# Projections of the second attention block in quarters between its steps

## The chip, the cores and the metric

The kernel runs on one core of a Trainium2 chip. The core has five engines with an instruction queue each, which meet only at semaphores: TensorE (PE; its weight loads are listed apart as PEld), VectorE (DVE), ScalarE (ACT), GpSimd (POOL) and SyncE (SP, here only for transfers). Matmul results land in PSUM and have to be copied out by DVE or ACT. The metric is the device time of one launch in microseconds: 8117.06 before, the median of three runs (8109.08 to 8117.98).

## The reference, cut to what matters

Two transformer blocks run over 64 sequences of 144 tokens with 192 features, in fp32. The change is in the attention of the second block (12 heads of 64 features, the diagonal of the scores masked out):

```python
qkv = x @ W_qkv                                   # x: (64, 144, 192), W_qkv: (192, 3*768)
q, k, v = (to_heads(t) for t in jnp.split(qkv, 3, axis=-1))
dots = jnp.einsum('bhid,bhjd->bhij', q, k) * scale[None, :, None, None]
dots = jnp.where(diag[None, None], -jnp.inf, dots)
out = jnp.einsum('bhij,bhjd->bhid', jax.nn.softmax(dots, axis=-1), v)
return out.transpose(0, 2, 1, 3).reshape(b, n, h * d) @ W_out + b_out
```

Ahead of it stand the patch embedding, the first attention (its heads are mixed before and after the softmax) and a mixture of eight experts; behind it a third attention, a router and a feed-forward stage. None of these is edited.

## The kernel before, in words

After a short prologue that embeds the patches, a hardware loop runs 16 times; each turn takes a group of four sequences (576 tokens) through all stages. Every engine has its own program, written out by hand; the order of the instructions in it is the order of the work on that engine. Nothing is scheduled by a planner.

PSUM is divided into four slots of two banks each. `psum_units()` lists every use of a slot ("unit") in the order in which PE fills them, and a unit's place in this list, modulo 4, is its slot. `begin(key)` on PE waits until the slot's previous unit (four places earlier in the list) was emptied, and further until the units that it reads were. The last matmul of a unit raises `psum_filled`; the instruction on DVE or ACT that reads it last raises `psum_emptied` of that slot. So the list decides both the order on PE and which earlier copy a unit waits for.

The attention of the second block works on head pairs (`hp`, six of them) and, within a pair, on the four sequences of the group: 24 steps `s`, and three more to drain. In the text, S, T, O and Q, K, V stand for these units:

- **Q1, K1, V1** of a head pair, 288 columns twice for queries and keys (L1441), 8 tiles of 72 tokens for the values (L1436). DVE scales Q out of PSUM (L1042) and copies both halves of V (L1046), ACT copies K (L694). Q, K and V have two SBUF buffers each, used by turns of the pairs.
- **S1(s)**, the scores of two heads of one sequence: four matmuls (L1398), each followed by two small bf16 ones that add the mask (L1402). DVE takes the negated maxima (L1034), then ACT runs four exponentials with row sums (L398), which empties the slot. DVE forms the reciprocals (L1054) and multiplies (L1056).
- **T1(s-2)**, in step s: eight transposes of the probabilities (L1412), copied out by ACT in even steps and by DVE in odd ones.
- **O1(s-3)**, in step s: four matmuls, probabilities times values (L1422), copied out by DVE in even steps and by ACT in odd ones.

PE's step is S, T, O. At every fourth step the three projections of the pair that starts there stand ahead of S, in one block. In the first pair this block is laced with the end of the layer norm: Q, K and V of tokens 0 to 287, then the transposes of the second half (`LN 2,1`, L1194), which wait for `ln_ready`, then Q, K and V of tokens 288 to 575. Behind the last O stand the output projection (`P1`, L1225) and the layer norms of the last block.

Of the kernel before, what the change touches and what calls it, by code (L numbers as in the profile page):

```python
# [26 lines left out]
ALU = mybir.AluOpType  # L27
# [5 lines left out]
GB = 4  # L33
# [4 lines left out]
CH = 2 * TOK  # L38
# [23 lines left out]

def psum_units():
# [24 lines left out]
    u += [("LN", 2, 0), ("LN", 2, 1)]  # L88
    for s in range(STEPS + 3):
        if s % 4 == 0 and s < STEPS:  # L90
            u += [("Q1", s // 4), ("K1", s // 4), ("V1", s // 4)]
        if s < STEPS:
            u.append(("S1", s))
        if 2 <= s < STEPS + 2:
            u.append(("T1", s - 2))
        if s >= 3:
            u.append(("O1", s - 3))
    u += [("P1", 0), ("P1", 1), ("LN", 4, 0), ("LN", 4, 1)]
# [29 lines left out]
def program(nc, a, out):  # L128

    with ExitStack() as ctx:  # L130
# [545 lines left out]
        def _(act):  # L676
# [14 lines left out]
            with act.Fori(0, GROUPS) as g:  # L691
# [32 lines left out]
                chunk(("LN", 2, 1), 1)  # L724
                for s in range(STEPS + 3):
                    if s % 4 == 0 and s < STEPS:
                        hp = s // 4
                        copy(("K1", hp), k1[hp % 2].rearrange("p (c n) -> p c n", c=2), c288(("K1", hp), 128))
# [53 lines left out]
        def _(dve):  # L782
# [47 lines left out]
            with dve.Fori(0, GROUPS) as g:  # L830
# [206 lines left out]

                for s in range(STEPS + 3):
                    if s % 4 == 0 and s < STEPS:
                        hp = s // 4  # L1040
                        filled(dve, g, ("Q1", hp))
                        nc.vector.tensor_scalar(q1[hp % 2].rearrange("p (c n) -> p c n", c=2), c288(("Q1", hp), 128),  # L1042
                                                scale1[:, hp:hp + 1], None, ALU.mult).then_inc(to_empty(("Q1", hp)), 1)
                        filled(dve, g, ("V1", hp))
                        for c in range(2):
                            ins = nc.vector.tensor_copy(v1[hp % 2][:, 4 * c:4 * c + 4],  # L1046
                                                        slot(("V1", hp))[0:T72, c, :].rearrange("p (j a d) -> p j a d", j=4, a=2))
                        ins.then_inc(to_empty(("V1", hp)), 1)
# [112 lines left out]
        def _(pe):  # L1161
# [17 lines left out]
            with pe.Fori(0, GROUPS) as g:  # L1179
# [249 lines left out]

                def project1(name, hp, s, c):  # L1430

                    cols = slice(hp * 128, (hp + 1) * 128)
                    if name == "V1":
                        for t in range(4 * c, 4 * c + 4):
                            for hf in range(2):
                                ins = nc.tensor.matmul(s[0:T72, c, (t % 4) * 128:(t % 4 + 1) * 128],  # L1436
                                                       fm_x[:, hf, t * T72:(t + 1) * T72], qkv1_w[:, hf, 2, cols],
                                                       start=(hf == 0), stop=(hf == 1))
                    else:
                        for hf in range(2):  # L1440
                            ins = nc.tensor.matmul(s[0:128, c, 0:CH], qkv1_w[:, hf, 0 if name == "Q1" else 1, cols],  # L1441
                                                   fm_x[:, hf, c * CH:(c + 1) * CH], start=(hf == 0), stop=(hf == 1))
# [133 lines left out]
```

## Time and profile before

| | |
|---|---|
| median of three runs | 8117.06 us |
| the profiled execution: its time, its span | 8104.77 us, 8103.0 us |
| PE busy, PEld busy | 6518.8 us (80%), 5673.1 us (70%) |
| DVE busy | 3714.9 us (46%) |
| ACT busy | 2472.4 us (31%) |
| POOL busy | 1630.2 us (20%) |
| DMA, mean over the span | 14 GB/s |
| TensorE clock granted, mean | 0.859 |

The span is nearly all of the time. "Granted clock" is the share of TensorE's 2.4 GHz that was let through; it has two levels, 1.00 (2.4 GHz) and 0.50 (1.2 GHz), and the 0.859 is a mean over both. A busy share is an average over very different stages, so what a change in one stage is worth has to be read in that stage.

### The profile page before, as it was taken

The page shows a single profiled execution, that of the slowest core. Times are in us where ns is not written, and L with a number is a line of the kernel's source. Part 1 is how long each engine was busy: PE and PEld are TensorE (multiplying, and loading weights), DVE is VectorE, ACT ScalarE, POOL GpSimd, SP SyncE. Part 2 cuts the span into 40 slices and gives each one's busy share as a digit, 9 for nine tenths or more (in the row PEclk, how much of TensorE's full clock was granted, in tenths as well). Part 3 has the DMA queues.
Part 4 walks back from the last instruction along what each step waited for, and adds up shares of the span by engine and source line. Part 5 has one row for each costly group of instructions (what it writes and reads, how often), then busy time and mean ns, then how long its engine had stood idle before and what let it go on. Part 6 is the DMA issues. An engine that isn't in the chain of part 4 may idle for free.

```text
span 8103.0 us, 169953 instructions
## 1 busy us (share of the span) xinstructions
PE 6518.8 (80%) x66768; PEld 5673.1 (70%) x66768; DVE 3714.9 (46%) x8985; ACT 2472.4 (31%) x8912; POOL 1630.2 (20%) x1850
## 2 busy tenths in 40 slices
PE   6788887878878787887878878788787887878878
PEld 5677676776767677776767767777677676776767
DVE  3353553535435354353643535445354453544535
ACT  2132332324323142231422314224142241422413
POOL 3112121121212212022130211203112031121311
PEclk8788888888888898887988878899798897888978
DMA  4000000000000000000000000000000000000000
GB/s 108 21 8 16 7 9 20 8 18 4 8 21 8 21 1 11 18 8 21 2 18 11 8 21 2 18 11 8 21 1 19 10 8 21 1 21 8 8 21 3
DMA packets 118089, 117.27 MB, mean 14 GB/s; under 512 B 47292, under 2 KB 106530, under 8 KB 117132
## 3 DMA queue, kind: packets, MB, share of 16 engines
q1 hardware_dynamic: 99676, 61.22, 2.9%
q0 software_dynamic: 16016, 43.50, 1.9%
q8 instruction: 574, 9.40, 0.5%
q14 instruction: 287, 2.35, 0.1%
q10 hardware_dynamic: 1536, 0.79, 0.0%
HBM read 57.83 MB, written 40.82 MB: 12 GB/s over the span
## 4 chain that ended last, share of the span: by engine, by line
PE 46%; issue 36%; POOL 6%; DVE 6%; ACT 3%; DMA 2%; SPq 0%; DVEq 0%; POOLq 0%; ACTq 0%
PE ps L1214 7%; PE ps L1277 6%; PE ps L1365 6%; PE ps L1225 6%; PE ps L1302 5%; PE ps L1383 5%; PE ps L1249 3%; PE ps L1234 2%; POOL arena L646 2%; POOL expert_rows L638 2%; ACT arena L390 2%; PE ps L1194 1%; POOL rstd L591 1%; DVE arena L381 1%; PE ps L1272 1%
## 5 line engine op out<-in xcount | busy, mean ns | idle before, releaser
L694 ACT COPY arena<-ps 72x576 f32<-72x576 f32 (+5 forms) x624 | 336.3, 539 | 2462.2 <-PE ps L1194 1399.1
L390 ACT ACTIVATE arena<-ps,negmax 108x144 f32<-108x144 f32 x2048 | 750.9, 382 | 601.5 <-DVE negmax L934 601.5
L877 DVE COPY arena<-ps 72x576 f32<-72x576 f32 (+4 forms) x736 | 430.2, 585 | 914.2 <-PE ps L1383 327.3
L1194 PE MATMUL ps<-ident,arena 96*96 96x96 f32 x1344 | 215.9, 319 | 734.1 <-DVE arena L862 604.9
L591 POOL TENSOR_TENSOR rstd<-var_eps,minus_half 96x3 f32<-96x3 f32 x192 | 168.9, 880 | 2916.0 <-DVE var_eps L855 2875.7
L398 ACT ACTIVATE arena<-ps,negmax 72x144 f32<-72x144 f32 x1536 | 560.6, 376 | 535.6 <-DVE negmax L1034 534.7
L1194 PEld LDWEIGHTS ps<-ident,arena 96*96 96x96 f32 x1344 | 163.4, 165 | 788.2 <-DVE arena L862 463.7
L613 POOL TENSOR_TENSOR arena<-arena,mix_in 96x432 f32<-96x432 f32 x512 | 568.3, 1133 | 521.6 <-PE ps L1277 297.1
L1249 PE MATMUL ps<-arena 72*32 72x72 f32 x18432 | 506.7, 244 | 75.4 <-DVE arena L877 34.6
L1277 PE MATMUL ps<-arena 97*108 97x144 f32 (+1 forms) x4096 | 544.1, 285 | 14.5 <-ACT arena L694 14.5
L1249 PEld LDWEIGHTS ps<-arena 72*32 72x32 f32 x18432 | 447.7, 120 | 134.7 <-DVE arena L877 48.3
L934 DVE TENSOR_REDUCE negmax<-ps 108x4 f32<-108x576 f32 x512 | 384.7, 751 | 327.4 <-PE ps L1277 301.7
L1277 PEld LDWEIGHTS ps<-arena 97*108 97x108 f32 (+1 forms) x4096 | 511.2, 172 | 22.6 <-issue 22.1
L1441 PE MATMUL ps<-arena,qkv_w 96*128 96x288 f32 x1536 | 502.9, 490 | 29.8 <-DVE arena L877 18.2
L1365 PE MATMUL ps<-arena,moe_wi 96*128 96x180 f32 x3072 | 503.9, 322 | 0.0
L1365 PEld LDWEIGHTS ps<-arena,moe_wi 96*128 96x128 f32 x3072 | 476.3, 193 | 11.3
L1441 PEld LDWEIGHTS ps<-arena,qkv_w 96*128 96x128 f32 x1536 | 343.7, 231 | 160.8 <-issue 43.3
L1302 PE MATMUL ps<-mix_out,arena 109*72 109x108 f32 x4096 | 452.8, 266 | 0.0
L390 ACT ACTIVATION_READ_ACCUMULATOR arena<-ps,negmax 108x1 f32 x2048 | 423.8, 207 | 0.0
L1302 PEld LDWEIGHTS ps<-mix_out,arena 109*72 109x72 f32 x4096 | 410.4, 149 | 18.3 <-issue 3.2
L613 POOL TENSOR_TENSOR arena<-arena,own_head 96x216 f32<-96x216 f32 x512 | 284.7, 581 | 656.8 <-PE ps L1272 433.2
L942 DVE TENSOR_TENSOR arena<-arena,rinv 108x576 f32<-108x576 f32 x512 | 397.2, 776 | 21.6 <-DVE rinv L940 4.3
(225 smaller groups left out, 12164.4 us busy)
## 6 DMA issues: line engine op xcount, KB each, us to landing
arena<-expert_rows SPq DMA_DIRECT2D x48, 360.0 KB, 5.1
result_rows<-arena SPq DMA_DIRECT2D x128, 96.0 KB
h<-arena SPq DMA_DIRECT2D x16, 432.0 KB, 3.9
out<-h SPq DMA_DIRECT2D x16, 432.0 KB, 3.6
result_rows<-arena SPq DMA_DIRECT2D x256, 19.5 KB
moe_wi<-in_moe_wi POOLq DMA_DIRECT2D x8, 576.0 KB, 15.3
moe_wo<-in_moe_wo POOLq DMA_DIRECT2D x8, 576.0 KB, 16.7
arena<-in_x SPq DMA_DIRECT2D x32, 96.0 KB, 3.0
```

The lines of the kernel that those rows point to most:

```text
L390: ins = nc.scalar.activation(probs0[t % 3][0:RP, i, :], s[0:RP, i // 2, (i % 2) * TOK:(i % 2 + 1) * TOK], ACT.Exp, bias=negmax[t % 3][:, i ...
L398: ins = nc.scalar.activation(p12[s % 3][:, i // 2, i % 2, :], slot(("S1", s))[0:T72, i // 2, (i % 2) * TOK:(i % 2 + 1) * TOK], ACT.Exp, bi ...
L613: ins = nc.gpsimd.tensor_tensor(qg0[t % 3][0:HT, hf, 0:PN * n].rearrange("p (n g) -> p n g", g=n), q[:, hf, c0:c0 + PN].unsqueeze(2).to_br ...
L877: nc.vector.tensor_copy(out_, in_).then_inc(to_empty(key_), 1)
L1194: ins = nc.tensor.transpose(s[0:HT, hf, (j % HALF) * HT:(j % HALF + 1) * HT], src[:, j, hf * HT:(hf + 1) * HT], ident[0:HT, 0:HT])
L1214: ins = nc.tensor.matmul(s[0:m, c, 0:CH], w(hf), x[0:HT, hf, c * CH:(c + 1) * CH], start=(hf == 0), stop=(hf == 1))
L1225: ins = nc.tensor.matmul(o[:, j % HALF], x[0:k, f, j * HT:(j + 1) * HT], w[0:k, f, :], start=(f == 0), stop=(f == parts - 1))
L1249: ins = nc.tensor.matmul(s[32 * q:32 * q + 32, hf, e * n + at_col:e * n + at_col + T72], x(mh)[:, hf * HT + 32 * q:hf * HT + 32 * q + 32], ...
L1277: ins = nc.tensor.matmul(s[0:RP, i // 2, (i % 2) * TOK:(i % 2 + 1) * TOK], qg0[t % 3][0:r, hf, i * RP:(i + 1) * RP], k[0:r, hf, b * TOK:(b ...
L1302: ins = nc.tensor.matmul(o, p[:, i, mh * T72:(mh + 1) * T72], mix_out[:], start=True, stop=True)
L1365: ins = nc.tensor.matmul(s[:, (f % 4) // 2, (f % 2) * CAP:(f % 2 + 1) * CAP], moe_wi[:, hf, e, f * 128:(f + 1) * 128], xe[:, hf, e * CAP:( ...
L1441: ins = nc.tensor.matmul(s[0:128, c, 0:CH], qkv1_w[:, hf, 0 if name == "Q1" else 1, cols], fm_x[:, hf, c * CH:(c + 1) * CH], start=(hf == ...
```

## The change

The projections of the next head pair no longer stand in one block ahead of the pair. They are cut into four quarters, and one quarter stands at the end of each of the four steps before, behind O: Q, then K, then the first half of V, then the second half. V becomes two units, `("V1", hp, 0)` and `("V1", hp, 1)`, which take a PSUM slot each, so that the list of units grows from 257 to 263 per group. The copies move with them: DVE scales Q at the end of a step with `s % 4 == 0` and copies the first half of V where it is 2; ACT copies K where it is 1 and the second half of V (till now DVE's) where it is 3. The last pair's four steps have no quarter. At the start of the stage only Q and K of the first tokens stand ahead of the layer norm's transposes; V of the first pair is projected whole behind them.

```diff
+def next_pair(s):
+    hp, r = divmod(s, GB)
+    return (("Q1", hp + 1), ("K1", hp + 1), ("V1", hp + 1, 0), ("V1", hp + 1, 1))[r]
...
+    u += [("Q1", 0), ("K1", 0), ("V1", 0, 0), ("V1", 0, 1)]
     for s in range(STEPS + 3):
-        if s % 4 == 0 and s < STEPS:
-            u += [("Q1", s // 4), ("K1", s // 4), ("V1", s // 4)]
         if s < STEPS:
             u.append(("S1", s))
         if 2 <= s < STEPS + 2:
             u.append(("T1", s - 2))
         if s >= 3:
             u.append(("O1", s - 3))
+        if s < STEPS - GB:
+            u.append(next_pair(s))
...
+                    if s < STEPS - GB and s % GB == 1:
+                        keys1(s // GB + 1)
+                    if s < STEPS - GB and s % GB == 3:
+                        values1(s // GB + 1)
...
+                    if s < STEPS - GB and s % GB == 0:
+                        queries1(s // GB + 1)
+                    if s < STEPS - GB and s % GB == 2:
+                        values1(s // GB + 1)
...
+                def values1(hp, c, s):
+                    cols = slice(hp * 128, (hp + 1) * 128)
+                    for t in range(4):
+                        at = (4 * c + t) * T72
+                        for hf in range(2):
+                            ins = nc.tensor.matmul(s[0:T72, 0, t * 128:(t + 1) * 128],
+                                                   fm_x[:, hf, at:at + T72], qkv1_w[:, hf, 2, cols],
+                                                   start=(hf == 0), stop=(hf == 1))
+                    ins.then_inc(psum_filled, 1)
...
+                turned = begin(("LN", 2, 1))
+                slots = [begin((name, 0), [("LN", 2, 0)]) for name in ("Q1", "K1")]
+                for name, s in zip(("Q1", "K1"), slots):
+                    project1(name, 0, s, 0)
+                pe.wait_ge(ln_ready, g * 12 + 6)
+                turn_tile(turned, 1, tm_z)
+                emptied(pe, g, ("LN", 2, 1))
+                for name, s in zip(("Q1", "K1"), slots):
+                    project1(name, 0, s, 1)
+                for c in range(2):
+                    values1(0, c, begin(("V1", 0, c)))
...
+                    if s_ < STEPS - GB:
+                        name, hp, *c = next_pair(s_)
+                        s = begin((name, hp, *c))
+                        if name == "V1":
+                            values1(hp, c[0], s)
+                        else:
+                            for c in range(2):
+                                project1(name, hp, s, c)
```

On PE, the start of the stage reads so before. `ps0` to `ps3` are the four PSUM slots; `arena` holds tokens, probabilities, queries and keys; 128x288 rows are Q and K, 72x128 rows V, 96x96 rows the layer norm's transposes.

```order
L1441 MATMUL ps0<-arena,qkv1_w 128x288 x2
L1441 MATMUL ps1<-arena,qkv1_w 128x288 x2
L1436 MATMUL ps2<-qkv1_w,arena 72x128 x8
L1456 REGISTER_ALU
L1194 MATMUL ps3<-ident,arena 96x96 x6
L1441 MATMUL ps0<-arena,qkv1_w 128x288 x2
L1441 MATMUL ps1<-arena,qkv1_w 128x288 x2
L1436 MATMUL ps2<-qkv1_w,arena 72x128 x8
```

And so now:

```order
L1466 MATMUL ps0<-arena,qkv1_w 128x288 x2
L1466 MATMUL ps1<-arena,qkv1_w 128x288 x2
L1475 REGISTER_ALU
L1216 MATMUL ps3<-ident,arena 96x96 x6
L368 REGISTER_ALU
L1466 MATMUL ps0<-arena,qkv1_w 128x288 x2
L1466 MATMUL ps1<-arena,qkv1_w 128x288 x2
L1457 MATMUL ps2<-qkv1_w,arena 72x128 x8
L1457 MATMUL ps3<-qkv1_w,arena 72x128 x8
```

The eight V matmuls that stood between Q, K and the transposes now stand behind the second halves of Q and K.

In the steady part of the stage, from the end of one step to the next S, PE's program had a block of Q, K and V once in four steps (here pair 1), and S, T and O alone otherwise. The waits are the semaphores of the instruction; the rows of S after its first are left out ("...").

```order
L1422 MATMUL ps1<-arena 64x144 [waits psum_emptied1,psum_emptied2]
L1422 MATMUL ps1<-arena 64x144 x3
L1441 MATMUL ps2<-arena,qkv1_w 128x288 [waits psum_emptied2]
L1441 MATMUL ps2<-arena,qkv1_w 128x288 x3
L1441 MATMUL ps3<-arena,qkv1_w 128x288 [waits psum_emptied3]
L1441 MATMUL ps3<-arena,qkv1_w 128x288 x3
L1188 REGISTER_ALU
L1436 MATMUL ps0<-qkv1_w,arena 72x128 [waits psum_emptied0]
L1436 MATMUL ps0<-qkv1_w,arena 72x128 x15
L361 REGISTER_ALU
L1398 MATMUL ps1<-arena 72x144 [waits psum_emptied1,psum_emptied3,psum_emptied2]
```

Now each step ends in one quarter:

```order
L1434 MATMUL ps0<-ident,arena 72x72 [waits psum_emptied0]
L1434 MATMUL ps0<-ident,arena 72x72 x7
L1444 MATMUL ps1<-arena 64x144 [waits psum_emptied3,psum_emptied1,psum_emptied2,psum_emptied0]
L1444 MATMUL ps1<-arena 64x144 x3
L1466 MATMUL ps2<-arena,qkv1_w 128x288 [waits psum_emptied2]
L1466 MATMUL ps2<-arena,qkv1_w 128x288 x3
L1210 REGISTER_ALU [waits psum_emptied1]
L1420 MATMUL ps3<-arena 72x144 [waits psum_emptied3]
```

With four units in a step, each kind has a slot of its own from step 3 to step 20: S uses `ps3`, T `ps0`, O `ps1` and the quarter `ps2`. So S(s+1) waits for the exponentials of S(s), where before it was T(s-1), later in step s+1, that stood in the slot of S(s).

On DVE, the head of a pair read so before (72x576 is T's copy, 128x576 the scaling of Q, 72x512 the two halves of V, the reduction the maxima of S):

```order
L877 COPY arena<-ps 72x576 [waits psum_filled]
L354 REGISTER_ALU
L1042 TENSOR_SCALAR arena<-ps,scale 128x576 [waits psum_filled]
L354 REGISTER_ALU
L1046 COPY arena<-ps 72x512 [waits psum_filled]
L1046 COPY arena<-ps 72x512
L354 REGISTER_ALU
L1034 TENSOR_REDUCE negmax<-ps 72x4 [waits psum_filled]
```

Now the first step of a pair ends so (128x144 is O's copy), and the next one begins:

```order
L1074 TENSOR_TENSOR arena<-arena,rinv 72x576 [waits vec_step]
L361 REGISTER_ALU
L894 COPY arena<-ps 128x144 [waits psum_filled]
L361 REGISTER_ALU
L1057 TENSOR_SCALAR arena<-ps,scale 128x576 [waits psum_filled]
L361 REGISTER_ALU
L1051 TENSOR_REDUCE negmax<-ps 72x4 [waits psum_filled]
```

The copy of Q now stands alone between a step's last copy and the next maxima, and the copy of V is gone from this place: its first half ends the step with `s % 4 == 2` in the same way, its second half is ACT's.

## Rows read from the trace of the kernel before

**Rows 1.** The page, part 1, busy time of the engines.
```profile
PE 6518.8 (80%) x66768; PEld 5673.1 (70%) x66768; DVE 3714.9 (46%) x8985; ACT 2472.4 (31%) x8912; POOL 1630.2 (20%) x1850
```

**Rows 2.** Windows: stretch, length, each engine's busy, PEclk (granted clock); 16 second attentions.
```profile
332.30:450.80 118.50, 108.83 (x1063) 89.78 (x1063) 65.10 (x131) 50.07 (x224) 3.46 (x2) 0.89 0.01 1
...
1336.10:1449.30 113.20, 103.42 (x1063) 85.99 (x1063) 65.02 (x131) 50.09 (x224) 3.47 (x2) 0.94 0.01 2
...
sum 1858.90, PE 1703.20 PEld 1409.64 DVE 1041.12 ACT 801.44 POOL 55.57; mean PE 106.45 PEld 88.10 DVE 65.07 ACT 50.09 POOL 3.47
```

**Rows 3.** Windows, from this stage's end to its next start, two of fifteen.
```profile
450.80:834.10 383.30, 299.09 (x3104) 265.18 (x3103) 166.37 (x429) 104.50 (x334) 96.25 (x109) 0.85 0.06 15
...
1449.30:1834.50 385.20, 300.58 (x3102) 266.37 (x3102) 166.22 (x428) 104.40 (x334) 96.23 (x109) 0.84 0.06 15
```

**Rows 4.** Timeline, PE, pair 2: start, us, line, tiles, records [idle before, releaser].
```profile
372.12 4.15 PE L1441 MATMUL ps<-arena,qkv_w 96*128 96x288 f32 x16
376.10 3.66 PE L1436 MATMUL ps<-qkv_w,arena 96*72 96x128 f32 x32
379.69 0.48 PE L1398 MATMUL ps<-arena 64*72 64x144 f32 x4
...
383.38 0.69 PE L1412 MATMUL ps<-ident,arena 72*72 72x72 f32 x8 [0.72 <-ACT arena L398]
...
384.64 0.48 PE L1398 MATMUL ps<-arena 64*72 64x144 f32 x4
...
388.06 0.67 PE L1412 MATMUL ps<-ident,arena 72*72 72x72 f32 x8 [0.44 <-ACT arena L398]
...
389.30 4.15 PE L1441 MATMUL ps<-arena,qkv_w 96*128 96x288 f32 x16
```

**Rows 5.** Timeline, DVE's maxima and ACT's first exponential of S at 384.64.
```profile
385.58 0.75 DVE L1034 TENSOR_REDUCE negmax<-ps 72x4 f32<-72x576 f32 x1 [0.54 <-PE ps L1402]
...
386.37 0.38 ACT L398 ACTIVATE arena<-ps,negmax 72x144 f32<-72x144 f32 x1 [0.90 <-DVE negmax L1034]
```

**Rows 6.** Groups by line and form, 330 to 465 us: DVE's copy of Q.
```profile
L1042 DVE TENSOR_SCALAR arena<-ps,scale 128x576 f32<-128x576 f32 x6 | 4.9, 818 | 16.0 <-PE ps L1441 16.0
```

**Rows 7.** Timeline, PE, start of the stage and pair 0.
```profile
332.29 4.18 PE L1441 MATMUL ps<-arena,qkv_w 96*128 96x288 f32 x8 [1.14 <-DVE arena L877]
...
338.45 0.66 PE L1194 MATMUL ps<-ident,arena 96*96 96x96 f32 x6
339.83 2.21 PE L1441 MATMUL ps<-arena,qkv_w 96*128 96x288 f32 x8 [0.72 <-ACT arena L694]
...
343.71 0.48 PE L1398 MATMUL ps<-arena 64*72 64x144 f32 x4
...
348.40 0.70 PE L1412 MATMUL ps<-ident,arena 72*72 72x72 f32 x8 [2.41 <-DVE arena L1056]
...
352.33 6.75 PE L1441 MATMUL ps<-arena,qkv_w 96*128 96x288 f32 x16
```

**Rows 8.** Timeline, DVE, the layer norm that the transposes wait for.
```profile
337.25 0.95 DVE L862 TENSOR_SCALAR arena<-h,mean,rstd 96x192 f32<-96x192 f32 x3 [0.96 <-POOL rstd L591]
```

**Rows 9.** Windows inside the first stage, cut where the granted clock changes.
```profile
332.30:337.10 4.80, 4.80 (x12) 3.56 (x13) 3.71 (x15) 0.00 (x0) 0.72 (x1) 0.50 0.00 0
337.20:350.70 13.50, 10.26 (x123) 8.97 (x121) 7.56 (x15) 5.92 (x27) 2.64 (x2) 1.00 0.01 2
...
350.90:357.60 6.70, 6.43 (x19) 4.62 (x20) 2.18 (x3) 1.84 (x10) 0.00 (x0) 0.50 0.00 0
...
398.60:402.00 3.40, 2.59 (x42) 2.02 (x40) 3.33 (x8) 3.04 (x16) 0.00 (x0) 1.00 0.00 0
402.10:415.60 13.50, 13.50 (x77) 10.33 (x76) 5.09 (x10) 4.38 (x22) 0.00 (x0) 0.50 0.01 1
```

**Rows 10.** Timeline, PE, the last pair: its first S, its last O.
```profile
437.17 0.48 PE L1398 MATMUL ps<-arena 64*72 64x144 f32 x4
...
450.12 0.71 PE L1422 MATMUL ps<-arena 72*64 72x144 f32 x8 [0.25 <-issue]
```

More of the change, by code:

```diff
@@ L724, in _, with keys1, values1 @@
                 chunk(("LN", 2, 1), 1)
+                def keys1(hp):
+                    copy(("K1", hp), k1[hp % 2].rearrange("p (c n) -> p c n", c=2), c288(("K1", hp), 128))
+                def values1(hp):
+                    copy(("V1", hp, 1), v1[hp % 2][:, 4:8],
+                         slot(("V1", hp, 1))[0:T72, 0, :].rearrange("p (j a d) -> p j a d", j=4, a=2))
+                keys1(0)
+                values1(0)
                 for s in range(STEPS + 3):
-                    if s % 4 == 0 and s < STEPS:
-                        hp = s // 4
-                        copy(("K1", hp), k1[hp % 2].rearrange("p (c n) -> p c n", c=2), c288(("K1", hp), 128))
                     if s < STEPS:
@@ L1036, in max_pair, with queries1, values1 @@
                                             AX.X, ALU.max, negate=True).then_inc(max_ready[1], 1)
-                for s in range(STEPS + 3):
[L1039 to L1048, printed above, removed]
+                def queries1(hp):
+                    filled(dve, g, ("Q1", hp))
+                    nc.vector.tensor_scalar(q1[hp % 2].rearrange("p (c n) -> p c n", c=2), c288(("Q1", hp), 128),
+                                            scale1[:, hp:hp + 1], None, ALU.mult).then_inc(to_empty(("Q1", hp)), 1)
+                def values1(hp):
+                    copy(("V1", hp, 0), v1[hp % 2][:, 0:4],
+                         slot(("V1", hp, 0))[0:T72, 0, :].rearrange("p (j a d) -> p j a d", j=4, a=2))
+                queries1(0)
+                values1(0)
+                for s in range(STEPS + 3):
                     if s < STEPS:
@@ L1430, in project1 @@
                 def project1(name, hp, s, c):
                     cols = slice(hp * 128, (hp + 1) * 128)
[L1433 to L1442, printed above, removed]
+                    for hf in range(2):
+                        ins = nc.tensor.matmul(s[0:128, c, 0:CH], qkv1_w[:, hf, 0 if name == "Q1" else 1, cols],
+                                               fm_x[:, hf, c * CH:(c + 1) * CH], start=(hf == 0), stop=(hf == 1))
@@ L1443, in project1 @@
                     if c == 1:
                         ins.then_inc(psum_filled, 1)
-                for s_ in range(STEPS + 3):
-                    if s_ % 4 == 0 and s_ < STEPS:
-                        hp = s_ // 4
-                        units = ("Q1", "K1", "V1")
-                        if hp == 0:
-                            turned = begin(("LN", 2, 1))
-                            slots = [begin((name, hp), [("LN", 2, 0)]) for name in units]
-                            for name, s in zip(units, slots):
-                                project1(name, hp, s, 0)
-                            pe.wait_ge(ln_ready, g * 12 + 6)
-                            turn_tile(turned, 1, tm_z)
-                            emptied(pe, g, ("LN", 2, 1))
-                            for name, s in zip(units, slots):
-                                project1(name, hp, s, 1)
-                        else:
-                            for name in units:
-                                s = begin((name, hp))
-                                for c in range(2):
-                                    project1(name, hp, s, c)
+                turned = begin(("LN", 2, 1))
@@ L1473, in _ @@
                         attend(("O1", s_ - 3), pt1[(s_ - 3) % 2], lambda t, a_: v1[hp % 2][:, t, a_, :], b,
-                               [("T1", s_ - 3), ("V1", hp)])
+                               [("T1", s_ - 3)] + both("V1", hp))
+                    if s_ < STEPS - GB:
[6 more added lines that the diff above has]
+                                project1(name, hp, s, c)
                 for i in range(2):
```

## The prediction, made before the changed kernel ran

> **What bounds the kernel now.** The page comes first: PE is busy for 80% of the span, the next engine for 46% [rows 1]. That only says where to look; the stage decides. So the second attention of each of the 16 groups was read by itself, as windows from its first projection to its last O. They come in two lengths, nine of 118.5 us and seven of 113.2 us, 1858.9 us in all, a mean of 116.2 us, in which PE is busy for 106.5 and DVE for 65.1 [rows 2]. The two kinds differ in the granted clock, 0.89 against 0.94. Between two such stages lie 383.3 us behind a long stage and 385.2 behind a short one [rows 3].
>
> PE's timeline shows what ends last. Pair 2 takes 389.30 - 372.12 = 17.18 us at full clock. 379.69 - 372.12 = 7.57 are the projections, the other 9.61 four steps of S, T and O with two waits of 0.72 and 0.44 us for ACT's exponentials [rows 4]. So PE is the bound, but in the four steps it is at times held by the softmax, and in the projections the softmax engines idle.
>
> The chain of one S is readable there. S starts at 384.64, the maxima at 385.58, the exponentials at 386.37, and the T that stands in the same PSUM slot starts at 388.06 [rows 4, 5]. From the start of S to the next use of its slot it takes 388.06 - 384.64 = 3.42 us, with nothing in front of the maxima on DVE or of the exponentials on ACT.
>
> **The change part by part.** The number of matmuls, their columns and what is copied stay the same. No DMA moves, and POOL's instructions are as before. What moves is the place of the projections on PE and of their copies on DVE and ACT, and the slots. I go through one group.
>
> *Waits in pairs 1 to 4.* The pure PE work of a pair is 17.18 - 0.72 - 0.44 = 16.02 us, 4.0 us per step once each step has a quarter. Each S now waits for the exponentials of the S before it, as it has that one's slot. That takes 3.42 us, less than the 4.0 us of the step. On DVE the copy of Q stands directly ahead of the maxima. It starts some 0.2 us after the quarter's end and takes 0.82 [rows 6], so it ends about 0.1 us after the moment the maxima would start (0.94 after S). The chain is then about 3.5 us and still fits, with 0.5 to spare. The other copies fall between. Both waits go, and nothing takes their place: 4 x 1.16 = 4.6 us gained.
>
> *Pair 0.* From S(0) at 343.71 to the projections of pair 1 at 352.33 are 8.6 us [rows 7]. The work in it is four S of about 0.8, two T of 0.62 and one O of 0.65, some 4.9 us (T from 388.06 and S from 379.69 to their successors give these sizes). The rest is the wait of 2.41 us for the first normalized probabilities, smaller ones, and a low clock at the end. With a quarter of about 1.9 us behind each of these S, the chain has 2.7 us per step and two steps before T(0): 3.7 us gained.
>
> *The low clock behind pair 0.* The clock is at 0.50 from 350.9 to 357.6 [rows 9], right behind the stretch with these waits, and costs the projections of pair 1: Q and K take 6.75 us instead of 4.15 [rows 7, 4]. Filled with quarters, the stretch should keep its clock: 2.6 us gained.
>
> *The low clock in pair 3.* In the nine long stages it falls again, from 402.1 to 415.6, behind 3.4 us of steps without projections in which PE was busy for 2.59 [rows 9]. The difference of the two kinds of stage prices it: 118.5 - 113.2 = 5.3 us. With quarters no stretch of these 64 us consists of S, T and O alone; PE has no wait there. I take all of it as gained, in nine groups of 16.
>
> The Trainium skill (TensorE: Matmul & The Clock Gate, "A second HAM failure mode: psum-queue depth-cycling") holds that short pauses of PE between groups of matmuls, made by the cycling through PSUM, are enough to swing the clock, and that each swing is paid for. The pause-ridden stretch at 398.6 with its fall at 402.0 agrees. By that rule a waiting S in every step would lower the clock all over, which is the third rival below.
>
> *The last pair.* It has no quarters; from its first S to the end of its last O stay 450.83 - 437.17 = 13.7 us [rows 10]. As before, such steps can lose the clock at their end; seven groups do now, which is the 385.2 - 383.3 = 1.9 us behind the short stages.
>
> *The start of the stage, a loss.* Now Q and K (4.18 us at the low clock) end at 336.47, and V of the first tokens, which used to fill the time until the layer norm, stands behind. The layer norm's tiles are ready at 337.25 + 0.95 = 338.20 [rows 8], so PE idles for 1.8 us, and V's 1.83 us (half of 3.66) come later: at least 1.8 us lost. The clock was at 0.50 until 337.1 and rose after PE had been busy without a gap, as it did at 415.6 [rows 9]. With the gap ahead of it I expect that it doesn't rise there, but only in the second halves. Then the transposes take 1.2 us instead of 0.66, ACT's copy and its wait follow as before (0.72), Q and K start at 340.3 instead of 339.83 and take 4.1 instead of 2.0, and two V quarters of 1.8 follow: S(0) at 348.0 instead of 343.71, 4.3 us lost. The ends are 1.8 and 4.3; I take 4.3, since both rises shown have only gapless work ahead of them.
>
> *Sum.* The stage becomes: start 348.0 - 332.3 = 15.7; pair 0 with the quarters 4.9 + 7.57 = 12.5; pairs 1 to 4 4 x 16.02 = 64.1; last pair and drain 13.7: 106.0 us. (Taken from 118.5 or 113.2, the single terms give 106.6, so the working is good to 0.6 us.) Saved are 12.5 us in nine groups and 7.2 in seven, 9 x 12.5 + 7 x 7.2 = 163 us. What may come back is the clock in the last pair's steps and in the stages behind. Between none (it falls as often as now) and 9 x 1.9 = 17 us (the nine groups that don't pay it now do), I take the middle, 8 us. So 155 us less than the execution's 8104.77: 7950. The median of the runs lies 12.3 above that execution, so the prediction for the median is 7962 us.
>
> **The rivals.**
> 1. *The clock rises at the start as before.* For it: the gap comes at its very end, 0.6 us before the rise. Against it: no row shows a rise with a gap in front. It saves 2.5 us more in each group, 40 in all: 7922.
> 2. *The clock falls early in the last pair.* Its 13.7 us are the longest run of S, T and O without a projection, longer than the 9.6 us behind which it fell in nine groups. Against it: in the first group it doesn't fall there (415.7 on is at full clock until after this stage). If it falls in all 16 at the price of 5.3 us, 85 us come back, less what the seven groups pay behind the stage now (13): 8034.
> 3. *The clock stays as uneven as it is.* If quarters among the steps don't keep it up, only the waits are gained: 3.2 (pair 0's 3.7 without the half microsecond that is clock) + 4.6 - 4.3 = 3.5 us per group, 56 in all: 8061. For it: ahead of the fall at 402.0 the only longer pause was one wait for ACT, of the kind that every pair has. Against it: the 3.4 us ahead of that fall hold no projection [rows 9], and each new step is nearly half projection.
> 4. *Slower: the slot of S becomes the bound.* One chain, S, maxima, exponentials, next S, now runs through every step from 4 to 20; before, it closed only behind a T, two units later. If the copies of the quarter get fully in front of it, Q's 0.82 on DVE and K's or T's 0.64 on ACT, it is 3.42 + 0.82 + 0.64 = 4.9 us, 0.9 more than the step, and 17 steps cost 15 us: a stage of 121 us, 4.8 more than the mean of 116.2 now, 77 in all: 8194. It decides from a chain of 4.0 on, and the whole is slower from 4.6 on. Against it: both copies start when their quarter ends, about 0.8 us before S is filled, and by the rows they end within 0.1 us of the maxima.
> 5. *The change doesn't do what it says.* The order on PE shows the quarters behind O in 20 steps, so this would mean that the wait at T was only covered up, by something else as late: no change, 8117. I see no such row.
>
> **How the numbers follow.** Forecast 0.52; rival 1 0.12; rival 2 0.14; rival 3 0.11; rival 4 0.07; rival 5 0.04. 0.2% or 16 us is about what a measurement of this kernel can tell from no change. Faster by more than that are the forecast and rivals 1 to 3 (0.89), the same rival 5 (0.04), slower rival 4 (0.07). The range runs from 7900, below rival 1 by the uncertainty of the terms, to 8050, which takes in rival 2 and the upper bound of what comes back and leaves out rivals 4 and 5 and most of 3.
>
> **What would show it.** In the changed kernel's trace: in steps 4 to 20 PE's rows of T have no idle behind L405 (the exponentials) and S has none or little; a pair takes 16.0 us; the granted clock stays at 1.00 from the second halves of Q and K to the last pair; S(0) starts 15.7 us after the first projection, with 1.8 us idle before the transposes; a stage is 106 us long, in all groups alike. The forecast is wrong if S waits for the exponentials in steady steps (rival 4), if windows in pairs 1 to 4 show 0.50 (rival 3) or those in the last pair do (rival 2), or if the stages between take more than 385 us.

## The result

| | before | changed |
|---|---|---|
| median, four runs each | 8113.07 us (8106.18 to 8117.98) | 7999.69 us (7997.14 to 8002.44) |
| the profiled execution, span | 8103.0 us | 8000.7 us |
| second attention, sum of 16 | 1858.9 us | 1747.2 us |
| the stretches between, sum of 15 | 5760.5 us | 5769.4 us |
| granted clock, mean | 0.859 | 0.861 |

The median before was 8117.06 us over three of these four runs; the fourth brings it to 8113.07. The ratio is 0.9857, with a 95% interval from 0.9843 to 0.9872: 113 us faster, where 155 had been forecast. 7999.69 lies in the range of 7900 to 8050 and 38 us above the predicted 7962.

Of the page, the busy times of the engines, the answer to [rows 1]:

```profile
PE 6503.6 (81%) x66768; PEld 5618.4 (70%) x66768; DVE 3676.2 (46%) x8889; ACT 2536.5 (32%) x9008; POOL 1630.3 (20%) x1850
```

PE has the same 66768 records of matmuls. 96 instructions went from DVE to ACT, one half of V per pair and group.

The windows of the 16 stages, from the first projection to the last O (stretch, length, busy PE, PEld, DVE, ACT, POOL, then PEclk), answer [rows 2]:

```profile
333.20:443.10 109.90, 106.18 (x1063) 85.82 (x1064) 62.55 (x126) 54.16 (x230) 3.46 (x2) 0.92 0.01 2
...
2807.10:2914.70 107.60, 103.67 (x1063) 83.52 (x1063) 62.58 (x126) 54.14 (x230) 3.46 (x2) 0.94 0.01 2
...
sum 1747.20, PE 1686.62 PEld 1361.81 DVE 1001.30 ACT 866.06 POOL 55.45; mean PE 105.41 PEld 85.11 DVE 62.58 ACT 54.13 POOL 3.47
```

The mean stage went from 116.2 to 109.2 us. 16 x 7.0 = 112 us is more than the 8103.0 - 8000.7 = 102 us that lie between the two profiled executions; the stretches between the stages grew by 9 us in sum. Again there are two kinds, eleven of 109.9 and five of 107.6, but they differ at another place than before. The first stage, cut where the clock changes (to be held against [rows 9]):

```profile
333.20:347.60 14.40, 11.78 (x34) 8.54 (x35) 5.53 (x20) 1.27 (x2) 3.46 (x2) 0.50 0.00 1
347.70:439.70 92.00, 90.96 (x1006) 74.56 (x1004) 56.05 (x105) 51.94 (x226) 0.00 (x0) 1.00 0.01 2
439.80:443.00 3.20, 3.20 (x25) 2.47 (x25) 0.87 (x2) 0.84 (x2) 0.00 (x0) 0.50 0.02 5
```

The two falls inside the stage are gone: 92 us on end at full clock. In their place the low clock at the start, 4.8 us long before, lasts 14.4 us. PE's timeline of that start (start, us, line, tiles, records, idle before and its releaser) answers [rows 7]:

```profile
333.17 4.18 PE L1466 MATMUL ps<-arena,qkv_w 96*128 96x288 f32 x8 [1.04 <-DVE arena L894]
339.24 1.20 PE L1216 MATMUL ps<-ident,arena 96*96 96x96 f32 x6 [1.90 <-DVE arena L879]
341.16 4.21 PE L1466 MATMUL ps<-arena,qkv_w 96*128 96x288 f32 x8 [0.72 <-ACT arena L701]
345.17 4.86 PE L1457 MATMUL ps<-qkv_w,arena 96*72 96x128 f32 x32
349.95 0.48 PE L1420 MATMUL ps<-arena 64*72 64x144 f32 x4
```

The forecast idle of 1.8 us stands in the second row as 1.90. S(0) comes 16.8 us after the first projection, against 11.4 before and 15.7 predicted. In the five shorter stages the clock is back at 11.6 to 11.8 instead of 14.4 to 15.0 us, and S(0) comes at 15.4 to 15.5.

A steady pair, the answer to [rows 4], from its Q quarter to the next pair's (the second score row and the mask rows of each step left out):

```profile
365.13 2.21 PE L1466 MATMUL ps<-arena,qkv_w 96*128 96x288 f32 x8
367.27 0.47 PE L1420 MATMUL ps<-arena 64*72 64x144 f32 x4
...
368.09 0.69 PE L1434 MATMUL ps<-ident,arena 72*72 72x72 f32 x8
368.71 0.71 PE L1444 MATMUL ps<-arena 72*64 72x144 f32 x8
369.36 2.21 PE L1466 MATMUL ps<-arena,qkv_w 96*128 96x288 f32 x8
...
373.58 1.97 PE L1457 MATMUL ps<-qkv_w,arena 96*72 96x128 f32 x16
375.48 0.48 PE L1420 MATMUL ps<-arena 64*72 64x144 f32 x4
...
381.55 2.21 PE L1466 MATMUL ps<-arena,qkv_w 96*128 96x288 f32 x8
```

No row carries a wait: the two for the exponentials are gone. A pair takes 381.55 - 365.13 = 16.42 us instead of 17.18, but not the 16.02 predicted: Q takes 2.14 us from its start to the next S, where half of a Q and K block took 1.99, and V 1.90 instead of 1.79. Once per pair each, for Q, K and both halves of V, that is 0.52 us more.

### The profile page after: what moved, and what is told of

It is laid out like the page before. It is cut to its first block, busy times and chain, and to the rows that moved or that the text cites. A ratio compares the mean times of both kernels' runs of the same rounds, so it can differ in the third digit from the quotient of the medians.

```text
span 8000.7 us, 170002 instructions
## 1 busy us (share of the span) xinstructions
PE 6503.6 (81%) x66768; PEld 5618.4 (70%) x66768; DVE 3676.2 (46%) x8889; ACT 2536.5 (32%) x9008; POOL 1630.3 (20%) x1850
## 4 chain that ended last, share of the span: by engine, by line
PE 47%; issue 35%; POOL 6%; DVE 6%; ACT 3%; DMA 2%; SPq 0%; DVEq 0%; POOLq 0%; ACTq 0%
PE ps L1236 7%; PE ps L1299 6%; PE ps L1387 6%; PE ps L1247 6%; PE ps L1324 5%; PE ps L1405 5%; PE ps L1271 4%; PE ps L1256 3%; POOL arena L653 2%; POOL expert_rows L645 2%; ACT arena L397 1%; PE ps L1216 1%; POOL rstd L598 1%; PE ps L1294 1%; PE ps L1380 1%
## 5 line engine op out<-in xcount | busy, mean ns | idle before, releaser
L701 ACT COPY arena<-ps 72x512 f32<-72x512 f32 (+4 forms) x720 | 389.8, 542 | 2347.4 <-PE ps L1216 1413.6
L894 DVE COPY arena<-ps 72x576 f32<-72x576 f32 (+6 forms) x832 | 496.2, 596 | 1076.6 <-PE ps L1380 328.1
L1299 PE MATMUL ps<-arena 97*108 97x144 f32 (+1 forms) x4096 | 543.8, 285 | 11.6 <-ACT arena L701 11.6
L1466 PE MATMUL ps<-arena,qkv_w 96*128 96x288 f32 x1536 | 486.6, 466 | 28.4 <-DVE arena L894 16.8
L1051 DVE TENSOR_REDUCE negmax<-ps 72x4 f32<-72x576 f32 x384 | 289.4, 754 | 333.9 <-PE ps L1424 322.1
L1466 PEld LDWEIGHTS ps<-arena,qkv_w 96*128 96x128 f32 x1536 | 310.6, 213 | 142.4 <-issue 25.3
## 6 DMA issues: line engine op xcount, KB each, us to landing
moe_wo<-in_moe_wo POOLq DMA_DIRECT2D x8, 576.0 KB, 16.4
```

Of the source, the lines that this page charges most:

```text
L894: nc.vector.tensor_copy(out_, in_).then_inc(to_empty(key_), 1)
L1299: ins = nc.tensor.matmul(s[0:RP, i // 2, (i % 2) * TOK:(i % 2 + 1) * TOK], qg0[t % 3][0:r, hf, i * RP:(i + 1) * RP], k[0:r, hf, b * TOK:(b ...
```

## The experiments

Nine kernels ran. Their reasons: the long low clock at the start (first three), what lowers it in the steady part (fourth), what a quarter's end costs (fifth and sixth), and how much room the new order leaves to the softmax (the last three).

### V's first half ahead of the transposes again

```diff
-    u += [("LN", 2, 0), ("LN", 2, 1)]
-    u += [("Q1", 0), ("K1", 0), ("V1", 0, 0), ("V1", 0, 1)]
+    u += [("LN", 2, 0), ("V1", 0, 0), ("LN", 2, 1)]
+    u += [("Q1", 0), ("K1", 0), ("V1", 0, 1)]
...
+                values1(0, 0, begin(("V1", 0, 0), [("LN", 2, 0)]))
                 turned = begin(("LN", 2, 1))
...
```

> The changed kernel with one thing restored: the first half of V of the first pair is projected before Q and K, ahead of the layer norm's transposes, so that PE has work until the layer norm is ready; its copy on DVE goes ahead of Q's. The quarters between the steps stay. Theory A (the new order's gap ahead of the transposes keeps the clock at its lower level through the second halves of Q and K): the stage starts as in the kernel before, clock up about 4.8 us after the first projection, S(0) 11.4 us after it instead of 16.8 (11 groups) or 15.5 (5 groups), so 5.4 or 4.1 us less per group, 80 in all: 7920 us against 8000 of the changed kernel and 8113 of the kernel before. Theory B (the clock rises late for another reason, only V's own time was lost): 1.8 us per group, 29 in all: 7971 us.

7895.85 us, ratio to the kernel before 0.9728 (0.971 to 0.9747). PE's timeline and the windows of this kernel:

```profile
335.98 3.69 PE L1457 MATMUL ps<-qkv_w,arena 96*72 96x128 f32 x16 [0.84 <-DVE arena L894]
...
342.25 0.70 PE L1216 MATMUL ps<-ident,arena 96*96 96x96 f32 x6 [0.34 <-DVE arena L879]
...
347.56 0.47 PE L1420 MATMUL ps<-arena 64*72 64x144 f32 x4
```
```profile
336.00:340.10 4.10, 4.10 (x18) 3.96 (x19) 3.80 (x15) 0.00 (x0) 0.00 (x0) 0.50 0.00 0
340.30:439.10 98.80, 96.44 (x1041) 78.34 (x1041) 58.70 (x110) 53.55 (x230) 3.47 (x2) 1.00 0.01 2
...
sum 1658.80, PE 1625.00 PEld 1327.51 DVE 1002.96 ACT 865.59 POOL 55.60; mean PE 101.56 PEld 82.97 DVE 62.68 ACT 54.10 POOL 3.48
```

With PE busy up to the transposes (0.34 us of idle are left), the clock is up after 4.1 us (up to 5.2 in other groups), S(0) comes 11.6 us after the first projection, and the stage takes 1658.8 / 16 = 103.7 us. Theory A holds. The gain of 104 us over the changed kernel is 24 above its estimate. By the traces, whose spans are 110 us apart, the start itself gives 78 us, as estimated, and the last pair, which keeps its clock until within 1 us of its end, 10 more; another 5769.4 - 5748.3 = 21 us come from the stretches between the stages. This kernel beats both: 218 us below the kernel before. In its trace pair 0 takes 5.7 us less per group than before, pairs 1 to 4 3.1 us less by their waits and, in the nine groups that had the fall in pair 3, another 5.9 us by that.

### Only the start changed

```diff
-                            for name, s in zip(units, slots):
+                            for name, s in zip(units[:2], slots):
                                 project1(name, hp, s, 0)
...
-                            for name, s in zip(units, slots):
+                            for name, s in zip(units[:2], slots):
                                 project1(name, hp, s, 1)
+                            for c in range(2):
+                                project1("V1", hp, slots[2], c)
```

> The kernel before with only the start of the stage changed: V of the first pair stands whole behind the second halves of Q and K; all other projections stay in blocks ahead of their pairs. Theory A: the clock rises late and S(0) comes 4.1 to 5.4 us later in each group, 65 to 86 us slower than before: 8180 to 8200 us, and the waits for ACT and the two falls of the clock behind pair 0 and in pair 3 stay. Theory B: only V's time is lost, 29 us: 8142 us.

8219.20 us, ratio 1.0133 (1.0116 to 1.015), 105 us slower. Windows, the first stage whole, its start, and a later fall:

```profile
329.10:453.80 124.70, 113.81 (x1063) 93.33 (x1064) 65.15 (x132) 50.18 (x224) 3.46 (x2) 0.85 0.01 1
329.10:343.50 14.40, 11.87 (x34) 8.63 (x35) 5.49 (x19) 1.27 (x2) 3.46 (x2) 0.50 0.00 1
350.30:360.40 10.10, 9.91 (x51) 7.59 (x52) 4.72 (x9) 4.40 (x22) 0.00 (x0) 0.50 0.00 0
```

The start is as long as in the changed kernel, 14.4 us at low clock. The whole costs 20 us more than the upper end of A's estimate. The start itself takes what A says (S(0) comes 4.7 us later in the mean), but every stage is 122 us long or more: a fall of 13.6 us in pair 3 or 4 is in all 16 groups, where it had been in nine, and in seven groups the fall behind pair 0 is longer too (10.1 instead of 6.7 us). So the change is two changes in one: the quarters with a filled start bring 218 us, and the new start takes 104 or 105 of them back, measured with and without the quarters. Of these, 78 and 75 us are the start itself. The rest lies further on, at other places in the two cases, so it is in part luck that the two figures agree so closely.

### The gap filled with thrown-away work

```diff
                     project1(name, 0, s, 0)
+                values1(0, 0, slot(("V1", 0, 0)), False)
                 pe.wait_ge(ln_ready, g * 12 + 6)
...
```

> The changed kernel with eight redundant matmuls: the first half of V of the first pair is projected once ahead of the layer norm's transposes and thrown away, then again at its new place, so PE has 16 more records of V per group and no gap there. Theory A (the gap keeps the clock down): the clock rises about 4.8 us after the first projection as in the kernel before, S(0) comes at 11.4 + 1.8 = 13.3 us instead of 16.8 or 15.5, and more work takes less time: 3.5 us less in 11 groups, 2.2 in 5, 50 us in all, 7950 us. Theory B (the order alone, not the gap, costs the time): the same 8000 us or more.

7961.44 us, ratio 0.9812 (0.9795 to 0.983): 38 us faster than the changed kernel with eight matmuls more per group. The start in the windows and the timeline:

```profile
332.40:336.70 4.30, 4.30 (x10) 3.07 (x11) 3.75 (x16) 0.00 (x0) 0.15 (x1) 0.50 0.00 0
337.00:437.50 100.50, 98.48 (x1069) 80.63 (x1067) 58.81 (x110) 53.88 (x230) 3.01 (x2) 1.00 0.01 2
```
```profile
336.34 2.12 PE L1457 MATMUL ps<-qkv_w,arena 96*72 96x128 f32 x16
...
345.50 0.48 PE L1420 MATMUL ps<-arena 64*72 64x144 f32 x4
```

The order is the changed kernel's, only the gap is filled, and the clock is up after 4.3 us in this group and after 4.6 to 6.8 in the others; S(0) comes at 13.1 to 14.1 us. It is the gap that kept the clock down, not the order of V. Of the remaining 66 us to the first experiment, the traces put 34 into the stages (27 of them V's own time, the rest a low clock in the last pair, which is in 15 of these stages again) and 30 into the stretches between them.

### Quarters two by two

```diff
-    return (("Q1", hp + 1), ("K1", hp + 1), ("V1", hp + 1, 0), ("V1", hp + 1, 1))[r]
+    return {0: [("Q1", hp + 1), ("K1", hp + 1)], 2: [("V1", hp + 1, 0), ("V1", hp + 1, 1)]}.get(r, [])
...
```

> The changed kernel with the quarters taken two by two: Q and K of the next pair behind O of the pair's first step, both halves of V behind O of the third; the second and fourth step have none. The start is the changed kernel's. Theory A (PE is held only where S, T and O stand alone, and the clock falls only where they do so for several steps on end): two waits of about 0.5 us per pair come back, two quarter ends of 0.1 us less, a pair takes 17.2 us instead of 16.4, and the clock stays up in pairs 1 to 4: 4 us more per group, 8060 us. Theory B (any repeated pause of PE lowers the clock): it falls at least once in these pairs, 5 us more per group on top: 8145 us or more.

8041.35 us, ratio 0.9913 (0.9897 to 0.993). Windows from the clock's rise to the end of the first stage, and one wait of its pairs:

```profile
347.70:446.30 98.60, 93.16 (x1042) 77.75 (x1040) 56.46 (x106) 53.41 (x229) 0.00 (x0) 1.00 0.01 2
```
```profile
367.50 4.15 PE L1466 MATMUL ps<-arena,qkv_w 96*128 96x288 f32 x16
...
374.90 0.69 PE L1434 MATMUL ps<-ident,arena 72*72 72x72 f32 x8 [0.35 <-ACT arena L405]
...
384.40 1.97 PE L1466 MATMUL ps<-arena,qkv_w 96*128 96x288 f32 x7
```

The waits come back (0.35 each, not 0.5), a pair takes 16.9 us, and the clock stays up all the same, in all 16 groups from its rise to the last pair. Theory A holds in its sign: two steps of S, T and O on end, with a wait of 0.35 us, don't lower the clock. In the old order it fell among four such steps, with waits of 0.7 to 0.8 and 0.4 us; whether the number of steps or the length of the waits decides was not tried. The time was 19 us under A's estimate because of the shorter waits.

### The quarter behind S

```diff
+        if s < STEPS - GB:
+            u.append(next_pair(s))
         if 2 <= s < STEPS + 2:
             u.append(("T1", s - 2))
         if s >= 3:
             u.append(("O1", s - 3))
-        if s < STEPS - GB:
-            u.append(next_pair(s))
...
```

> The changed kernel with the quarter behind S instead of behind O in each step, so that T and not S follows it. In the changed kernel's trace a Q quarter takes 2.14 us to the next S and a V quarter 1.90, where half of the blocks before took 1.99 and 1.79. Theory A (a quarter's end costs 0.11 to 0.15 us whatever follows): no change, 8000 us. Theory B (it is S behind it that starts late): 0.13 us in 20 steps of 16 groups, 42 us less: 7958 us.

8029.38 us, ratio 0.9894 (0.9877 to 0.991): slower than the changed kernel by 30 us, which neither theory has. The timeline says why:

```profile
372.68 2.21 PE L1466 MATMUL ps<-arena,qkv_w 96*128 96x288 f32 x8 [0.32 <-DVE arena L1057]
374.73 0.67 PE L1434 MATMUL ps<-ident,arena 72*72 72x72 f32 x8
...
381.07 1.97 PE L1457 MATMUL ps<-qkv_w,arena 96*72 96x128 f32 x16 [0.18 <-DVE arena L894]
```

The first row is the K quarter: from its start to the T behind it are 2.05 us, 0.09 less than from a Q or K quarter to an S, as theory B has it. But DVE and ACT copied the quarter at the end of their step, now behind T's or O's copy, and the next quarter waited for its slot: K 0.32 us for the copy of Q (L1057), V's second half 0.18 us for that of the first. The test mixed two things and was repeated with the copies moved along.

### The quarter behind S, copied first

The edits of the first and of the last kernel together, and on DVE (on ACT likewise) the quarter's copy ahead of that of T or O:

```diff
+                    if s < STEPS - GB and s % GB == 0:
+                        queries1(s // GB + 1)
+                    if s < STEPS - GB and s % GB == 2:
+                        values1(s // GB + 1)
...
-                    if s < STEPS - GB and s % GB == 0:
-                        queries1(s // GB + 1)
-                    if s < STEPS - GB and s % GB == 2:
-                        values1(s // GB + 1)
```

> The kernel with V's first half ahead of the transposes (7896 us), and the quarter behind S instead of behind O, with the quarter's copy on DVE and ACT ahead of that of T or O. In the run with the quarter behind S and late copies, a quarter's end to T took 2.05 (Q) and 1.81 us (V), 0.09 less than to S, but the next quarter waited for the slot until the late copy was through. Theory A (that wait came from the place of the copy): it goes, 0.09 us in 20 steps of 16 groups are gained, 7867 us. Theory B (with the quarter behind S, S's own end costs as much as is saved): 7896 us or more.

7900.48 us, ratio 0.9739 (0.9703 to 0.9775), the same as the 7895.85 us without it. One pair in the timeline, then the sums of its 16 stages and of the 15 stretches between, and at last this latter sum for the first experiment:

```profile
370.88 1.97 PE L1457 MATMUL ps<-qkv_w,arena 96*72 96x128 f32 x16
372.68 0.67 PE L1434 MATMUL ps<-ident,arena 72*72 72x72 f32 x8
...
374.74 2.21 PE L1466 MATMUL ps<-arena,qkv_w 96*128 96x288 f32 x8
376.78 0.67 PE L1434 MATMUL ps<-ident,arena 72*72 72x72 f32 x8
```
```profile
sum 1632.30, PE 1599.19 PEld 1351.00 DVE 1026.82 ACT 884.67 POOL 55.55; mean PE 99.95 PEld 84.44 DVE 64.18 ACT 55.29 POOL 3.47
...
sum 5784.10, PE 4510.18 PEld 3997.64 DVE 2494.94 ACT 1561.07 POOL 1447.42; mean PE 300.68 PEld 266.51 DVE 166.33 ACT 104.07 POOL 96.49
```
```profile
sum 5748.30, PE 4473.10 PEld 3957.20 DVE 2492.09 ACT 1566.14 POOL 1445.59; mean PE 298.21 PEld 263.81 DVE 166.14 ACT 104.41 POOL 96.37
```

In the stage theory A holds: Q takes 2.04 us to T and V 1.80, the waits are gone, and the 16 stages together are 1658.8 - 1632.3 = 26.5 us shorter, near the 29 forecast. The stretches between are 5784.1 - 5748.3 = 35.8 us longer, and the whole gain is given back there. The trace shows where. Ten of the 15 stretches take 383.3 us in the mean, as the 383.2 of the first experiment; the other five take 389.2 to 393.8. In these five, and in no stretch of the first experiment, the clock falls again from 50 us behind the last O. A usual stretch, one of the five, and a low clock within it:

```profile
2387.00:2769.70 382.70, 297.81 (x3104) 263.82 (x3102) 166.08 (x428) 103.84 (x334) 96.23 (x109) 0.85 0.06 15
3356.60:3746.10 389.50, 304.44 (x3103) 271.21 (x3103) 166.95 (x428) 104.15 (x334) 97.17 (x109) 0.83 0.06 15
...
3416.60:3430.20 13.60, 13.26 (x100) 12.67 (x101) 9.53 (x16) 7.48 (x34) 3.23 (x6) 0.50 0.01 2
```

So the 36 us go with a lower clock in stages that were not edited. What makes it fall there in five groups is not shown.

### One and four more exponentials per step

```diff
             act.wait_ge(max_ready[1], g * STEPS + (s + 1))
+            for i in range(1):
+                nc.scalar.activation(spare[:, s % 3, i, :], slot(("S1", s))[0:T72, i // 2, (i % 2) * TOK:(i % 2 + 1) * TOK],
+                                     ACT.Exp, bias=negmax[s % 3][0:T72, i:i + 1])
...
```

With four, range(4) stands there.

> The changed kernel with one more exponential per step on ACT, ahead of the four real ones, whose result nobody reads: it makes the chain from S to the next use of its slot about 0.3 us longer (3.4 to 3.7 us) under a step of 4.0 to 4.2 us. Theory A (the chain has 0.5 us to spare in the steady steps): nothing in pairs 1 to 4; 0.3 us in some six steps of the last pair and the drain, 1.8 us per group, 8029 us. Theory B (the slot of S is already the bound in steady steps): 0.3 us in all 24 steps, 115 us more: 8115 us.

> The changed kernel with four such exponentials per step, 1.2 us: the chain is 4.6 us, longer than the step. Theory A: S waits for the exponentials of the S before it, 0.4 us in steps with Q or K and 0.65 in steps with V, about 10 us, and 1.2 us in six late steps: 17 us per group, 8270 us; the clock may fall in the last pair. Theory B: 1.2 us in all 24 steps, 29 us per group, 8460 us.

With one: 8025.21 us, ratio 0.9889 (0.9867 to 0.991), 26 us above the changed kernel (theory A: 29). With four: 8187.34 us, ratio 1.0088 (1.0066 to 1.0111), 188 us above it (theory A: 270, B: 460). PE's steady steps, from one T to the next, with one (first two rows) and with four (last two):

```profile
373.49 0.69 PE L1438 MATMUL ps<-ident,arena 72*72 72x72 f32 x8
...
377.47 0.69 PE L1438 MATMUL ps<-ident,arena 72*72 72x72 f32 x8
```
```profile
374.64 0.69 PE L1438 MATMUL ps<-ident,arena 72*72 72x72 f32 x8
...
379.04 0.69 PE L1438 MATMUL ps<-ident,arena 72*72 72x72 f32 x8
```

With one, a step with V takes the same 3.98 us as in the changed kernel: the longer chain costs nothing there. With four, each step takes 4.40 us, whatever its quarter. So the slot of S has become the bound just when its chain is longer than the step, and the chain is 3.42 + 4 x 0.25; an extra exponential costs 0.25 us, not the 0.3 that I had put in, which is why both came out cheaper.

The kernel with one also shows the first rival of the prediction. Windows of its first group's start:

```profile
330.80:334.70 3.90, 3.90 (x8) 2.42 (x8) 3.59 (x16) 0.00 (x0) 0.00 (x0) 0.51 0.00 0
334.80:338.10 3.30, 0.76 (x7) 0.50 (x6) 1.01 (x4) 0.53 (x1) 2.09 (x2) 1.00 0.01 2
338.20:344.90 6.70, 6.64 (x21) 5.37 (x22) 0.82 (x1) 0.64 (x2) 1.27 (x1) 0.50 0.00 0
```

Here the clock does rise during the first Q and K, in spite of what follows, and then falls again behind the gap (PE busy for 0.76 of 3.3 us), so that the second halves run at the low clock just the same. Three of the 16 groups do so, and their S(0) comes at 16.4 us.

### Four more exponentials in the kernel before

```diff
             act.wait_ge(max_ready[1], g * STEPS + (s + 1))
+            for i in range(4):
+                nc.scalar.activation(spare[:, s % 3, i, :], slot(("S1", s))[0:T72, i // 2, (i % 2) * TOK:(i % 2 + 1) * TOK],
+                                     ACT.Exp, bias=negmax[s % 3][0:T72, i:i + 1])
...
```

> The kernel before with the four extra exponentials per step on ACT (0.25 us each by the run of the changed kernel with them, which took 11 us more per group than the changed kernel). Theory A (in the old order the chain of S ends at a T only 0.82 us into the next step, without a projection between, so it binds in three of four steps): steps of S, T and O alone take 4.4 - 0.8 = 3.6 us instead of 2.1 to 2.9, a pair 20.4 instead of 17.2 us, 20 us more per group with the last pair, 8430 us, more if the clock falls more often. Theory B (both orders bear a longer chain equally): 11 us more per group, 8290 us.

8645.29 us, ratio 1.0639 (1.0608 to 1.067): 521 us above the kernel before, which ran at 8123.81 us beside it, where the same load cost the changed kernel 188. The window of the first stage, and a stretch of it:

```profile
331.00:480.80 149.80, 134.47 (x1063) 108.40 (x1063) 66.24 (x131) 75.45 (x320) 3.46 (x2) 0.72 0.01 1
393.90:407.50 13.60, 13.60 (x83) 10.39 (x84) 5.83 (x11) 8.32 (x38) 0.00 (x0) 0.50 0.01 2
```

Theory A named the direction and the reason (the chain binds in steps without a projection) but three fifths of the size: in the traces 34 us per group, not 20. The rest is the clock, which now falls in every pair, for 13.6 us each time in pairs 1 to 4. Each of these falls stands right behind a wait of 1.8 to 1.9 us (here PE waits until 393.15).

## Why the prediction came out as it did

The direction and the range hold, and so does the mechanism in the main; the gain was 113 us against 155 forecast, and four terms of the sum were mis-sized, the start, pair 0, pairs 1 to 4 and the last pair. By its steps:

- *Waits in pairs 1 to 4*: gone, as predicted, and nothing waits in their place; the chain of S is 3.4 us under a step of 4.0 to 4.2. But the term was too large. It priced a quarter by its share of an undivided block's time. Each quarter now ends ahead of an S, and that costs 0.15 us (Q, K) or 0.11 us (V) more, 0.52 us per pair. Against this, the two waits had cost 0.1 us more than their idle time of 1.16: from S to T it took 1.61 us (381.77 to 383.38) and 1.33 us (386.73 to 388.06) with the waits and 0.82 without. So a pair takes 16.42 us, not 16.02, 1.6 us per group. The quarter behind S showed that 0.09 us of each quarter's surplus goes when a T follows instead.
- *Pair 0*: from S(0) to S(4) 363.05 - 349.95 = 13.1 us instead of 12.5. The quarters' ends are most of it; besides, the prediction's own sizes (four S of 0.8, two T of 0.62, one O of 0.65) add up to 5.1 us and not to the 4.9 that it put in. The wait for the first probabilities and its followers are gone.
- *The two falls of the clock*: gone in all 16 groups, as predicted. The runs with longer chains show the link from both sides: more waiting, and it falls in every pair of the old order; quarters two by two, with short waits, and it stays up.
- *The last pair*: in the eleven long stages 14.1 to 14.4 us (428.70 to 443.05 in the first) instead of 13.7, as the clock falls some 3 us ahead of the end; in the five short ones 13.4. This was named as what may come back, and priced low: the 8 us taken for it nearly equal the 9 us that the stretches between grew by, and the part inside the stage comes on top.
- *The start*: the loss was seen and its mechanism was right; filled with useless work, the gap costs less than left empty. It was put at 4.3 us, near the 4.1 of the five short stages (15.5 against 11.4). In the other eleven the clock came back some 3 us later still, S(0) is at 16.8 to 17.1, and the loss is 5.6 us. The upper bound, built on a rise by the end of the second halves of Q and K, was no bound: in these eleven the low clock reaches into V.
- *The sum*: the stage was put at 106.0 us and is 109.2 in the mean: 1.2 us of the start in eleven groups (0.8 in the mean of all), 0.6 in pair 0, 1.6 in pairs 1 to 4, 0.2 in the last pair. That is 51 us for 16 groups. The 12 us added for the distance between profiled execution and median had no counterpart in the changed kernel, whose median lies 3 us below its profiled execution (7999.69 against 8002.44). That this took 15 us off the miss, from 52 to 38, is luck.
- *The rivals*: a clock that rises at the start as before (0.12) did so in no group, and the run with one more exponential shows that it would have helped little (S(0) at 16.4 us), since it falls again behind the gap. The early fall in the last pair (0.14) didn't come, only the late one above, and neither did the uneven clock (0.11). The slot of S as the bound (0.07) is real but lies 0.5 us beyond the steady steps, as worked out: one exponential more is free there, four are not.

The Trainium skill's rule that short pauses by PSUM cycling swing the clock (TensorE: Matmul & The Clock Gate, "A second HAM failure mode: psum-queue depth-cycling") agrees with the kernel before and with the one with four more exponentials in it, where the clock was at 0.50 from 393.9 to 407.5 behind a wait of 1.8 us. It is not every pause: with quarters two by two, waits of 0.35 us in each half pair left 98.6 us at full clock.

What stays open: why the clock in eleven of 16 groups came back some 3 us later at the start than in the other five. PE's order is the same in all. What the trace shows is a shift by tenths of a microsecond: in the five the low clock had begun 18.92 to 19.09 us ahead of the first projection, in the eleven 19.10 to 19.69, and in the three groups of the kernel with one more exponential that rose early, 19.94 to 20.00. Open is also why the stretches between lose their clock in five groups of the kernel with the quarter behind S. And the copy of V's second half went from DVE to ACT together with the quarters; what it does by itself was not tried.

## What to carry to other kernels

Work that hides nothing in the busy shares may still carry the clock. Before a filler is moved away from ahead of a wait, price the low clock that the wait can leave for all that follows, and not only the wait's own length; here the two were 105 us of 218. When a block is cut into pieces between other work, count the pieces' ends, and check which copy each PSUM slot then waits for.

## What the runs showed of the hardware

- Eight redundant fp32 matmuls per group, run in a gap of 1.9 us, made the kernel 38 us faster, since the 10 us behind them then ran at 2.4 GHz instead of 1.2 GHz.
- From the start of a Q or K quarter to the S behind it are 2.14 us, to a T behind it 2.05; for a V quarter 1.90 and 1.80.
- The same order of work on PE met the clock differently: in the changed kernel it rose 11.6 to 11.8 us after a stage's first projection in five groups and 14.4 to 15.0 us after it in eleven.
- In the first group of the kernel with one more exponential the clock rose at 334.8 us, in the first projection, and was back at 1.2 GHz from 338.2 to 344.9, behind 3.3 us in which PE was busy for 0.76. In the changed kernel, with the same order on PE, it stayed at 1.2 GHz for all of the first 14.4 us.
